# Second attention of a four-layer block: maxima of a pair group beside the probabilities of another, with PSUM divided anew

**Trace summary.** How to read it: one execution, slowest core, us unless ns; L and a number is a source line. 1 busy time by engine, 2 the same in 40 slices (tenths; PEclk the granted TensorE clock), 3 DMA queues, 4 the chain that set the end, 5 groups by cost and what they waited for, 6 DMA issues and landing times. The chain is left out here.

```text
span 736.1 us, 8573 instructions
## 1 busy us (share of the span) xinstructions
PE 644.2 (88%) x3252; PEld 467.7 (64%) x3252; DVE 459.9 (62%) x746; ACT 332.2 (45%) x486; POOL 97.4 (13%) x143
## 2 busy tenths in 40 slices
PE   4879999999999999785777989767768889999896
PEld 3657888888888888673334447744334457777674
DVE  3777444334643333688993356698976658874775
ACT  3574463233343233251006891430026875685960
POOL 2110000000000000442003450330004440000000
PEclk9999999999999999998999999989998999999999
DMA  7602422332222321000002010000000003033221
GB/s 270 242 1 86 129 85 86 104 110 76 96 86 86 103 97 28 1 0 1 1 4 90 1 58 1 0 1 0 4 4 2 30 17 114 28 102 87 71 87 57
DMA packets 14453, 45.05 MB, mean 61 GB/s; under 512 B 2888, under 2 KB 3400, under 8 KB 13904
## 3 DMA queue, kind: packets, MB, share of 16 engines
q1 hardware_dynamic: 14416, 44.57, 18.0%
HBM read 42.20 MB, written 2.10 MB: 60 GB/s over the span
## 5 line engine op out<-in xcount | busy, mean ns | idle before, releaser
L1292 PE MATMUL ps<-XTh,fwh 128*128 128x512 f32 x224 | 88.3, 394 | 0.0
L1293 PE MATMUL ps<-XTh,fwl 128*128 128x512 f32 x224 | 88.3, 394 | 0.0
L1294 PE MATMUL ps<-XTl,fwh 128*128 128x512 f32 x224 | 88.3, 394 | 0.0
L703 ACT ACTIVATE Pt<-ps 128x1024 f32<-128x1024 f32 (+1 forms) x96 | 77.0, 896 | 13.6 <-PE ps L1508 13.5
L814 DVE TENSOR_TENSOR fwl<-raw,fwh 128x1536 fp32r<-128x1536 f32 x28 | 49.2, 1756 | 43.9 <-ACT fwh L546 43.5
L536 POOL TENSOR_SCALAR_AFFINE_SELECT Pt<-Pt 128x256 f32<-128x256 f32 (+1 forms) x96 | 50.5, 536 | 163.9 <-ACT Pt L703 163.8
L1090 DVE TENSOR_REDUCE mtok<-ps 128x2 f32<-128x1024 f32 x64 | 66.7, 1083 | 2.6 <-PE ps L1467 1.9
L1037 DVE TENSOR_TENSOR hh<-sg,ps 128x512 f32<-128x512 f32 x28 | 19.3, 688 | 60.2 <-PE ps L1294 60.1
L1464 PE MATMUL ps<-Kop,Qop 128*128 128x384 f32 (+1 forms) x128 | 43.0, 418 | 13.6 <-DVE mtok L1095 5.3
L546 ACT ACTIVATE hhi<-hh 128x512 fp32r<-128x512 f32 x28 | 17.7, 633 | 82.2 <-DVE hh L1037 82.2
L546 ACT ACTIVATE fwh<-raw 128x1536 fp32r<-128x1536 f32 x28 | 41.6, 1486 | 25.0 <-PE ps L1294 25.0
(11 more groups left out here) (277 smaller groups left out, 1357.7 us busy)
## 6 DMA issues: line engine op xcount, KB each, us to landing
raw<-in_w_ffn SPq DMA_DIRECT2D x28, 768.0 KB, 4.3
raw<-in_w_moe SPq DMA_DIRECT2D x32, 256.0 KB, 2.7
raw<-in_w_qkv SPq DMA_DIRECT2D x5, 768.0 KB, 4.5
xT<-in_xT SPq DMA_DIRECT2D x2, 1024.0 KB, 8.9
xs<-in_x SPq DMA_DIRECT2D x2, 1024.0 KB, 10.1
raw<-in_w_o SPq DMA_DIRECT2D x4, 512.0 KB, 3.5
out<-xs SPq DMA_DIRECT2D x8, 256.0 KB, 2.5
bo<-in_bo SPq DMA_DIRECT2D x2, 256.0 KB, 6.1
```

The source lines that it names most:

```text
L703: nc.scalar.activation(out, src, ACT.Exp, scale=SCALE1).then_inc(s_p, 1)
L1292: mm(out, lh, rh, start=first, stop=False)
L1293: mm(out, ll, rh, start=False, stop=False)
L1294: return mm(out, lh, rl, start=False, stop=last)
```

**Timings so far.**

| | us |
|---|---|
| median of 3 executions | 748.5 |
| the three executions | 737.74, 748.5, 753.06 |
| the profiled execution | 737.82 |
| its span in the trace | 736.1 |
| TensorE matmul busy | 644.2 (88%) |
| VectorE busy | 459.9 (62%) |
| ScalarE busy | 332.2 (45%) |
| GpSimd busy | 97.4 (13%) |

**Reference program.**

```python
def _L1_attn_ref(x, w_qkv, b_qkv, w_o, b_o):
    qkv = x @ w_qkv.T + b_qkv
    q, k, v = jnp.split(qkv, [q_dim, q_dim + kv_dim], axis=-1)
    ...
    q = apply_rope(q, 0)
    k = apply_rope(k, 0)
    k = jnp.repeat(k, GROUP, axis=1)
    v = jnp.repeat(v, GROUP, axis=1)
    scores = jnp.einsum('bhqd,bhkd->bhqk', q, k) / math.sqrt(HEAD_DIM)
    scores = jnp.where(causal[None, None, :, :], scores, jnp.float32(-1e+20))
    attn = jax.nn.softmax(scores, axis=-1)
    out = jnp.einsum('bhqk,bhkd->bhqd', attn, v)
    out = out.transpose(0, 2, 1, 3).reshape(bs, seq_len, d_model)
    return out @ w_o.T + b_o

x = _layernorm(x + _L0_attn_ref(x, ...), axis=-1)
x = _layernorm(x + _L0_ffn_ref(x, ...), axis=-1)
x = _layernorm(x + _L1_attn_ref(x, ...), axis=-1)
x = _layernorm(x + _L1_ffn_ref(x, ...), axis=-1)
```

**Patch.** After 15 units of maxima on their own, the other 29 units of a batch are placed one by one between the probability units of the first head groups. Maxima rows are transposed, split and copied in four groups of four pairs instead of two of eight. PSUM is divided into three banks for probability scores (six once the maxima are through), two pairs of banks for maxima and one for P times V; each exponential reads one bank, so that five of six units of a group become two instructions. P times V of a group is issued in two half runs, after the second and the fourth unit of the next group. The rotary cosine product goes from GpSimd to VectorE, and GpSimd's residual add waits for the early maxima. In the second batch, the router's steps for the first batch move to later head groups.

```diff
+MAXSEQ = [(p, u) for p in range(PAIRS) for u in range(2 if p < EARLY else 3)]
+NMAX = len(MAXSEQ)
+ALONE = 15
+NEXP = 6 * NKV
+GP = PAIRS // 4
+MT_AFTER = [12 * (g + 1) - EARLY for g in range(4)]
+def max_bank(p, u):
+    return 4 + 2 * (p % 2) if p < EARLY and u == 2 else 3 + 2 * (MAXSEQ.index((p, u)) % 2)
+def place(v):
+    return v - ALONE
+EXP_OF = (2, 2, 2, 2, 2, 1)
+EXP_TO = tuple(sum(EXP_OF[:u]) for u in range(7))
+GEXP = EXP_TO[6]
+assert all(place(v) < 0 or place(v) % 6 in (4, 5) for v in MT_AFTER)
+PV = 7
+ROUTE = 6
+def exp_banks():
+    banks, before, last = [], [], {}
+    for i in range(NEXP):
+        ring = (0, 1, 2) if i <= max(place(MT_AFTER[3]), NMAX - ALONE) + 1 else (0, 1, 2, 3, 4, 5)
+        for a in range(EXP_OF[i % 6]):
+            r0 = min(ring, key=lambda r: last.get(r, -1))
+            before.append(last.get(r0))
+            last[r0] = len(banks)
+            banks.append(r0)
+    return banks, before
+EXP_BANK, EXP_BEFORE = exp_banks()
+OUT_AT = 4
+R_STRENGTH, R_RATIO, R_EXP, R_RANK = 33, 39, 42, 45
...
-                for half in range(2):
-                    sp.wait_ge(s_mth, 2 * b + half + 1)
-                    sp.wait_ge(s_mtl, 2 * b + half + 1)
+                for g4 in range(4):
+                    sp.wait_ge(s_mth, 4 * b + g4 + 1)
+                    sp.wait_ge(s_mtl, 4 * b + g4 + 1)
                     for k, mt in enumerate((mTh, mTl)):
                         for s in range(2):
                             row = HR * s + 3 * HD + k
-                            dst = f32(Qop[row:row + 1, HP * half:HP * (half + 1), :]).rearrange(
+                            dst = f32(Qop[row:row + 1, GP * g4:GP * (g4 + 1), :]).rearrange(
                                 "o p (t q) -> o (p t) q", q=P)
-                            src = f32(mt[half][HP * T * s:HP * T * (s + 1), :])
-                            sp.dma_start(dst, src).then_inc(s_md[half], 16)
+                            src = f32(mt[g4 % 2][GP * T * s:GP * T * (s + 1), :])
+                            sp.dma_start(dst, src).then_inc(s_md[g4], 16)
...
-                    nc.gpsimd.tensor_tensor(rope(rot[t % 2][:]), rope(x[:, 0:QK]), table(cosb, t),
-                                            ALU.mult).then_inc(s_cos, 1)
...
+                pool.wait_ge(s_mx, 3 * PAIRS * b + EARLY + 1)
                 pool.wait_ge(s_a1d, 64)
                 nc.gpsimd.tensor_tensor(xs[b][:], xs[b][:], bo1[:, None, :].to_broadcast([P, T, H]),
                                         ALU.add).then_inc(s_xb, 1)
...
+                def max_hi(i):
+                    for g4 in range(4):
+                        at = place(MT_AFTER[g4])
+                        if (at + 1 if at >= 0 else -1) == i:
+                            act.wait_ge(s_mt, 4 * b + g4 + 1)
+                            if g4 >= 2:
+                                act.wait_ge(s_md[g4 - 2], 64 * (b + 1))
+                            evac(mTh[g4 % 2][:], ps[0:2 * GP * T, PV, 0:P], s_mth)
                 def out_hi(G):
                     act.wait_ge(s_on, 4 * b + G + 1)
                     evac(OTh1[:, G, :], OT[:], s_ohi)
+                max_hi(-1)
                 act.wait_ge(s_v, T * (b + 1))
                 for gg in range(NKV):
                     gi = b * NKV + gg
-                    if b and gg == 3:
-                        first_exp(0)
                     if gi >= 2:
                         act.wait_ge(s_o, gi - 1)
                     for u in range(6):
-                        n_u = gi * 6 + u
-                        act.wait_ge(s_s2, n_u + 1)
-                        banks = 1 if u == 5 else 2
-                        r0 = 2 * (n_u % 3)
-                        src = ps[:, r0:r0 + banks, 0:UW[u] // banks]
-                        out = Pt[gg % 2][:, UO[u]:UO[u] + UW[u]].rearrange("p (a n) -> p a n", a=banks)
-                        nc.scalar.activation(out, src, ACT.Exp, scale=SCALE1).then_inc(s_p, 1)
+                        for a in range(EXP_OF[u]):
+                            n_u = GEXP * gg + EXP_TO[u] + a
+                            act.wait_ge(s_s2, b * NKV * GEXP + n_u + 1)
+                            w = UW[u] // EXP_OF[u]
+                            nc.scalar.activation(Pt[gg % 2][:, UO[u] + a * w:UO[u] + (a + 1) * w],
+                                                 ps[:, EXP_BANK[n_u], 0:w], ACT.Exp, scale=SCALE1).then_inc(s_p, 1)
+                        max_hi(6 * gg + u)
+                        if u == 1 and gg in (3, 5, 7):
+                            out_hi(gg // 2 - 1)
+                        if b and 6 * gg + u == R_EXP:
+                            first_exp(0)
...
-                    step(nc.vector.tensor_tensor(rope(t2[:]), rope(x[:, 0:QK])[:, :, :, ::-1], table(sinb, t),
-                                                 ALU.mult))
+                    nc.vector.tensor_tensor(rope(t2[:]), rope(x[:, 0:QK])[:, :, :, ::-1], table(sinb, t), ALU.mult)
+                    if t >= 2:
+                        dve.wait_ge(s_qhi, bt - 1)
+                    nc.vector.tensor_tensor(rope(r[:]), rope(x[:, 0:QK]), table(cosb, t), ALU.mult).then_inc(s_cos, 1)
+                    dve.wait_ge(s_cos, bt + 1)
+                    nc.vector.tensor_tensor(r[:], r[:], t2[:], ALU.add).then_inc(s_rot, 1)
...
+                def max_lo(v):
+                    for g4 in range(4):
+                        at = MT_AFTER[g4]
+                        if (at + 1 if place(at) >= 0 else at) == v:
+                            dve.wait_ge(s_mth, 4 * b + g4 + 1)
+                            if g4 >= 2:
+                                dve.wait_ge(s_md[g4 - 2], 64 * (b + 1))
+                            sub(mTl[g4 % 2][:], ps[0:2 * GP * T, PV, 0:P], mTh[g4 % 2][:], s_mtl)
+                for v in range(ALONE):
+                    maxima(*MAXSEQ[v])
+                    max_lo(v)
+                def out_tokens(gg):
+                    gi = b * NKV + gg
+                    dve.wait_ge(s_o, gi + 1)
+                    nc.vector.transpose(ob32[gg % 2][:].rearrange("p k c -> p (k c)"), ps[:, PV, :]).then_inc(s_oe, 1)
...
-                if b:
-                    dve.wait_ge(s_rcd, 48)
-                    step(nc.vector.memset(rk0[:], 0.0))
-                    strengths(0)
-                    first_logits(0)
-                for gg in range(NKV):
-                    if gg in (2, 4, 6):
-                        out_lo(gg // 2 - 1)
-                    if gg == NKV - 1:
-                        tp_lo(("A1", 1) if b == 0 else ("M", 0))
-                    out_normed(gg)
-                    if b and gg == 0:
-                        ratio(0, 5)
-                    if b and gg == 1:
+                for i in range(NEXP):
+                    v = ALONE + i
+                    if v < NMAX:
+                        maxima(*MAXSEQ[v])
+                    max_lo(v)
+                    done, r = i // 6 - 1, i % 6
+                    if done >= 0 and r == OUT_AT:
+                        out_tokens(done)
+                    if done >= 0 and r == OUT_AT + 1:
+                        out_normed(done)
+                    if done in (2, 4, 6) and r == 0:
+                        out_features(done // 2 - 1)
+                    if done in (2, 4, 6) and r == 3:
+                        out_lo(done // 2 - 1)
+                    if done in WO1_AT and r == 0:
+                        k = WO1_AT.index(done)
+                        split_lo(n + k, flat(wo1l[:, 2 * k:2 * k + 2, :]), flat(wo1h[:, 2 * k:2 * k + 2, :]))
+                    if b and i == R_STRENGTH:
+                        dve.wait_ge(s_rcd, 48)
+                        step(nc.vector.memset(rk0[:], 0.0))
+                        strengths(0)
+                        first_logits(0)
+                    if b and i == R_RATIO + 1:
+                        ratio(0, ROUTE)
+                    if b and i == R_EXP + 1:
                         ranks(0)
-                    if b and gg == 2:
-                        selected(0, 5)
-                    if gg in WO1_AT:
-                        k = WO1_AT.index(gg)
-                        split_lo(n, flat(wo1l[:, 2 * k:2 * k + 2, :]), flat(wo1h[:, 2 * k:2 * k + 2, :]))
-                        n += 1
+                    if b and i == R_RANK + 1:
+                        selected(0, ROUTE)
+                tp_lo(("A1", 1) if b == 0 else ("M", 0))
+                out_tokens(NKV - 1)
+                out_normed(NKV - 1)
+                out_features(NKV // 2 - 1)
...
-                for p in range(PAIRS):
-                    for u in range(2 if p < EARLY else 3):
-                        max_scores(p, u)
-                    if p in (HP, PAIRS - 1):
-                        half = int(p > HP)
-                        pe.wait_ge(s_mx, 3 * (b * PAIRS + HP * (half + 1)))
-                        nc.tensor.transpose(ps[0:2 * HP * T, 4, tok(half)],
```

(122 more changed lines are left out.)

7 lines of the change are left out of this document (removed).

**Estimate beforehand.** VectorE was taken to bound the second attention's maxima, ScalarE and TensorE its probabilities. Overlap (9 us a batch) plus rotation (4 us) gave 2 x 13 = 26 us, less a few; it expected 720 us, range 702 to 740.

**After the run.** The edit saved 3.7% of the run time.

The changed kernel takes 716.0 us (median of 10 executions, 713.56 to 718.77), the kernel before 752.15 us in the same comparison; the ratio is 0.963, 95% interval 0.956 to 0.971. This ratio sets fast executions against fast ones, and of the ten before only two were fast (737.74 and 748.5 us, mean 743.1), so that by it the change saves 27 us and not the 36 of the medians. The profiled execution of after has a span of 712.3 us at a mean granted TensorE clock of 0.973; that of before 736.1 us at 0.975.

The account below looks back on a forecast made before the run.

Parts of the forecast that it names:

- The main cause: Second attention: 29 of 44 maxima units leave their own phase, 29 us a batch, for 17 us given back beside probabilities.
- The rotation: Rope product to VectorE, residual add out of its way: the 4.65 us rotation takes about 0.8, saving 4 us a batch.
- the cost of one-bank exponentials: ScalarE, probability phase: 2 x 609 instead of 1034 ns, five splits a group, 0.9 us; 3 us over the last 3.2 groups.
- the waits in a merged group: Head group with two pairs of maxima beside it: 8.9 us on TensorE, 9.2 with in-order waits, against 5.75.
- the router's later work: Second batch: routing choices made later, part of a few us deducted from the 26 us, together with the four maxima transposes.
- The sum of 26 us: Whole kernel: saving of 2 x 13 us, from net 9 us a batch in attention and 4 us a batch in the rotation.
- the prediction's own deductions: A few us off the 26, for four maxima transposes where TensorE waits and for later routing choices in the second batch.

**Why the prediction was right in sum, and which steps were off.**

The forecast was 720 us with a range of 702 to 740; the changed kernel took 716.0 us against 752.15 before, or 743.1 by the executions that the ratio compares.

**The main cause held: VectorE's maxima were taken off a phase of their own and run where VectorE was idle.** The prediction said that the maxima phase was bounded by VectorE (24.27 of 25 us busy), the probability phase by TensorE and ScalarE (VectorE idle for two thirds), and that 29 of 44 maxima units could be put beside the latter. With the overlap undone and the rest of the change kept, the kernel takes 732.1 us, 16 us more than with the whole change. In the traces the stretch from the first full maxima unit to the last exponential falls from 95.0 to 83.5 us in the first batch and from 99.8 to 91.5 in the second, where the prediction had 9 us a batch.

**The rotation was the second cause, as forecast.** The prediction put 4 us a batch on the rotation sum that sat 4.65 us beside GpSimd's 4.49 us residual add. With the rotation alone put back into the changed kernel, it takes 724.4 us, 8.4 us more, and the 4.65 us sum is there again beside the add. With that add alone made to wait, in the kernel before, the longest such sum takes 0.88 us. So it was the add that held VectorE. The Trainium skill, page "SBUF — State Buffer", section "SBUF: two separate sides", says that VectorE and GpSimd share one pair of ports under an exclusive lock, which whichever operation starts first holds for its whole length, so that a VectorE operation with two SBUF inputs waits for a GpSimd one that reads SBUF. The trace agrees: the add begins 0.5 us before the sum, and the sum ends 0.7 us after the add.

**Mis-sized: the cost of one-bank exponentials,** that is, of cutting an exponential over two PSUM banks into two instructions. The prediction charged 2 x 609 - 1034 ns for each split, 0.9 us a group and 3 us a batch. With all maxima first, so that on ScalarE only the splitting differs from the old probability phase, its busy time rose by 2.2 us a batch (43.56 against 41.35 us), 0.28 us for each of eight groups, and the phase got shorter, 44.8 against 46.6 us. The recorded durations overlap: 22 exponentials of 384 or 512 columns ran in 10.42 us, 474 ns each. A mean duration from the table of groups was used as if it were a pace. The Trainium skill, page "ScalarE: Activation LUTs", section "What ACT_TABLE_LOAD costs", states that back-to-back ScalarE instructions overlap by about 93 ns. The trace agrees in kind, with an interval of 474 ns where the shortest record is 481.

**Mis-sized: the waits in a merged group,** a head group's probabilities with two pairs of maxima beside them. The prediction had 8.9 us of TensorE work and 0.3 us of waits, 9.2 us in all. The four merged groups that also carry P times V took 9.5 to 10.3 us, with TensorE busy for 8.57 to 8.99 us of each, so the work was right and the waits were 0.7 to 1.7 us. Where a transpose of maxima falls in, TensorE waits 1.01 us until VectorE has emptied the output bank that the transpose goes to, and the next P times V waits 1.07 us more until VectorE has read the transpose out of the same bank. Other groups were off as well. The first, without P times V, took 6.5 us where 9.2 were charged (its exponentials begin at 356.21 us, the next group's at 362.72). The sixth has no maxima left, and 6.7 us were charged for it; behind the last transpose and at a lower clock (0.68 in its first 5.3 us) it took 9.4 us. The last two took 11.3 us where 13.3 were charged. Together the probabilities of the first batch took 66.9 us, against some 66 by the prediction's terms: its errors nearly cancelled there, and that is luck. The maxima phase shrank by 31.8 us, from 48.4 to 16.6, where 29 were forecast.

**Given back: the router's later work.** The prediction allowed a few microseconds for it. In the second batch TensorE stood 6.19 us ahead of P times V, because VectorE did the router's block first (3.15 us of waiting for a load, 6.8 us of work) and emptied the output bank after it. The router logits then cost TensorE 2.51 us. The kernel before lost 1.8 and 0.8 us to that work in the same phase. With the loads issued earlier and the choice made three units sooner, those waits fell to 3.06 and 1.32 us. The kernel took 712.8 us, 3.2 us less, which the intervals do not quite part from noise; its trace is 3.1 us shorter in the part that the router's work touches.

**What the sum left out: the granted clock of the kernel before.** The sum of 26 us was read from a trace of 736.1 us and taken off a median of 748.5. That gives 722.5 us, and a few more with the prediction's own deductions. The 720 that it states is below its sum, so part of its nearness to 716.0 is luck. Among executions at nearly the same granted clock (0.973 to 0.977) the spans are 736.0 to 736.5 us before, 731.4 before with the rotation part of the change alone, 727.9 and 729.0 with everything but the overlap, 719.9 with everything but the rotation, and 711.9 to 712.5 with the whole change. At that clock the change saves 24 us, as the sum had it: some 16 by the overlap, 5 by the rotation (8 when it is taken from the whole change) and 3 by the rest (banks, half runs of P times V, one-bank pieces). For some of these kernels that rests on one or two executions.

At a clock of 0.964 to 0.966 the spans are 742.2 to 745.8 us before and 714.9 and 717.0 after, 25 to 31 us apart: the kernel before loses more where the clock falls. A second trace of it, 744.9 us, shows the maxima phase of its second batch at 53.9 us instead of 48.4, with TensorE granted half its clock (1.2 of 2.4 GHz) for 15 us of it; before that TensorE had been running in short units with a wait for VectorE behind each. The part of the maxima that still stands alone in the changed kernel, 16.6 or 16.7 us, was at full clock in both batches of all three traces of kernels with the overlap. That the overlap also saves such stretches fits these traces, but no run set the clock apart from it, so this part is not shown. The Trainium skill, page "TensorE: Matmul & The Clock Gate", section "What's actually happening", says that the gate knows two states, 1.2 and 2.4 GHz. The trace agrees: its windows reach a granted clock of 0.50 in those 15 us and 1.00 in the 48.4 us of the other batch.

**What to carry to other kernels.**

When two phases are bounded by different engines and depend on each other only group by group, price the merged step by the busy time of each engine in both phases; the largest sum plus the waits at the joints (here some 1 us each) is the new pace, and side work must not stand ahead of the instruction that frees a bank (here 6.19 us). Read the cost of splitting an instruction from the interval of back-to-back ones, not from its mean duration. Take a median and a trace for the baseline at the same granted clock before taking a sum from one off the other.

**What the runs showed of the hardware.**

Forty more ScalarE instructions over the same 8 x 5,120 columns cost 2.2 us of busy time, 55 ns each, while one of them is recorded with 481 to 1,014 ns.

A phase with TensorE busy for three quarters of the time in short units (36.45 of 48.4 us) kept the full clock in some traces and lost it in others: 48.4 us at 1.00 and 53.9 at 0.75 in the kernel before, 50.8 at 0.90 in the changed kernel with all maxima first and 51.3 at 0.87 in the kernel before with the rotation part alone, for the same 180 or 182 matmuls. VectorE, which sets the pace of that phase at full clock, was busy for 45.2 to 45.9 us in all four.
